# The seam between the graph stage and the expert stage: the last row tile's operand, the first expert lists and the first turns are put in another order

## The edit

The last row tile's period is taken out of VectorE's loop and written out: the first four `tokens` come ahead of both low halves, and `add_mask` and `add_high` come right behind the second low half and `head_scale`, ahead of the residual of tile 30, `rows_low` and `second_choice`. A second weight chunk goes into period 8, so that the chunks end one period earlier, and the lists of the first 6 expert tiles are loaded before that period's chunk work. On TensorE `x_turn(0, 0)` stands between the halves of the last u pass and `x_turn(0, 1)` behind it; `ranks(NQ - 2)` moves into the first hidden layer. The `xs` of the first two expert tiles lie in the weight staging buffer, since the usual place is still read by the last pass.

```diff
+        first_xs = [stage[:, 1, (1 - b) * CH // 2:(2 - b) * CH // 2].bitcast(F16) for b in range(2)]
...
+        def row_halves(m, b):
+
+            j = 2 * m + b
+            return first_xs[b] if isinstance(j, int) and j < 2 else xs[b]
+
         def chunks_of(t):
 
-            return [t] if t < 4 else [4, 5] if t == 4 else [t + 1] if t < NT - 1 else []
+            return [t] if t < 4 else [t + 1] if 4 < t < 8 else [t + 2] if 8 < t < NT - 2 else {4: [4, 5], 8: [9, 10]}.get(t, [])
...
# SyncE, in the loop over t
+                if t == NT - 2:
+                    sp.wait_ge(tiles_ready, 2)
+                    sp.wait_ge(table_put, 16 * (8 * EQ + 1))
+                    for j in range(EARLY):
+                        load_list(j // 2, j % 2)
                 for c in chunks_of(t):
                     sp.wait_ge(wlow_ready, c + 1)
                     if c >= HE * NCH:
                         store_split(c)
                     if c + 2 < NT:
                         load_w(c + 2)
-                if t == NT - 2:
-                    sp.wait_ge(tiles_ready, 2)
-                    sp.wait_ge(table_put, 16 * (8 * EQ + 1))
-                    for j in range(EARLY):
-                        load_list(j // 2, j % 2)
...
# ScalarE
-                act.activation(xs[b], early_xT if isinstance(j, int) and j < EARLY else xT[b],
+                if isinstance(j, int) and j < 2:
+                    act.wait_ge(wlow_ready, E * NCH)
+                act.activation(row_halves(m, b), early_xT if isinstance(j, int) and j < EARLY else xT[b],
                                ACT.Copy).then_inc(xs_ready, 1)
...
             x_parts(0, 0)
+            x_parts(0, 1)
             var_root(NPAIR - 1)
             hidden(0, 0)
             rows_high(NPAIR - 1)
             copy_turned(NPAIR - 1)
-            x_parts(0, 1)
             hidden(0, 1)
...
# VectorE
-            for t in range(NT):
+            for t in range(NT - 1):
                 if t > 0:
                     make_low(t, 0)
                 counts(t)
                 if t > 0:
                     make_low(t, 1)
-                if t == NT - 1:
-                    for j in range(4):
-                        tokens(j // 2, j % 2)
...
                 if t == NT - 3:
                     early_tiles()
+            for j in range(4):
+                tokens(j // 2, j % 2)
+            make_low(NT - 1, 0)
+            counts(NT - 1)
+            make_low(NT - 1, 1)
+            head_scale(NT - 1)
+            for h in range(2):
+                add_mask(NT - 1, h)
+            for h in range(2):
+                add_high(NT - 1, h)
+            residual(NT - 2)
+            rows_low(NPAIR - 2)
+            second_choice(NQ - 2)
             residual(NT - 1)
...
# TensorE
-            def u_pass(q, r):
+            def u_pass(q, r, between=None):
                 t, o = 4 * q + r, acc[r % 2][:, 0:D]
                 for h in range(2):
+                    if h == 1 and between:
+                        between()
                     wait(pe, u_ready, 2 * t + h + 1)
...
-            u_pass(NQ - 1, 3)
...
+            u_pass(NQ - 1, 3, between=lambda: x_turn(0, 0))
+            x_turn(0, 1)
             pe.wait_ge(tiles_ready, 2)
-            x_turn(0, 0)
-            ranks(NQ - 2)
-            hidden(0, 0)
+            hidden(0, 0, between=lambda: ranks(NQ - 2))
             turn(NPAIR - 1)
-            x_turn(0, 1)
             hidden(0, 1, between=lambda: router(NPAIR - 1, 1, NQ - 1))
```

More of the change, by code:

```diff
@@ L1276, in hidden @@
                         for c in range(DC):
-                            x_high, x_low = (xs[b][:, (h * DC + c) * TT:(h * DC + c + 1) * TT]
+                            x_high, x_low = (row_halves(m, b)[:, (h * DC + c) * TT:(h * DC + c + 1) * TT]
                                              for h in range(2))
```

## The computation

```python
# N=4096 rows, D=256, E=8 experts, K=2 per row, DFF=1024; all f32
mask = adj > 0
head = mask / max(sqrt(sum(mask, -1)), 1e-12)
inc  = adj + head
x1   = x + (inc @ layernorm(x)) / sum(inc, -1)
xn   = layernorm(x1)
p    = softmax(xn @ router_w.T)
w, i = top_k(p, 2);  w = w / (sum(w) + 1e-9)
h    = relu(xn @ w1[e].T + b1[e])          # for each expert e
o    = h @ w2[e].T + b2[e]
out  = x1 + sum over the row's two experts of w * o
```

## The kernel as it stood

| what | value |
|---|---|
| time, median of 3 | 972.63 us |
| profiled execution | 971.38 us, span 969.6 us |
| busy: PE, DVE, ACT, POOL | 910.2, 734.2, 625.4, 314.8 us |
| PE L1143, L1155, L1162, L1173 (four passes) | 119.9, 120.7, 120.4, 118.8 us |
| PE idle before L1173 (u pass), whole span | 6.2 us, ended by DVE L822 |
| PE busy and granted clock, 495 to 505 us | 10.00 us, 1.00 |
| the same, 505 to 515 us | 6.73 us, 1.00 |
| the same, 515 to 525 us | 6.12 us, 0.66 |
| the same, 525 to 535 us | 7.00 us, 1.00 |

### One profiled run, no edit

The page is one execution under the profiler, slowest core; times in us unless marked ns, Lnnn a source line. Parts: engine busy times, 40 slices in busy tenths (PEclk is TensorE's granted clock), DMA queues, the critical chain, the costliest instruction groups (busy, mean ns, idle before and its releaser), DMA issues.

```text
span 969.6 us, 24953 instructions
## 1 busy us (share of the span) xinstructions
PE 910.2 (94%) x8452; PEld 810.9 (84%) x8453; DVE 734.2 (76%) x1526; ACT 625.4 (64%) x834; POOL 314.8 (32%) x239
## 2 busy tenths in 40 slices
PE   0689999999999999999996998999999999999995
PEld 0478888888888888888885897999898999899994
DVE  5889999999999999999987755555556655555553
ACT  4799999999999999999962333443334433444331
POOL 1000001305022050310505554555445554555433
PEclk9899999999999999999998999999999999999998
DMA  9636568687877877688719943233222332233222
GB/s 340 238 113 231 202 195 269 156 296 194 276 254 186 292 211 268 220 220 284 215 65 341 256 69 57 45 49 52 51 43 44 49 53 48 43 49 49 54 33 33
DMA packets 63452, 148.93 MB, mean 154 GB/s; under 512 B 13872, under 2 KB 40752, under 8 KB 53552
## 3 DMA queue, kind: packets, MB, share of 16 engines
q1 hardware_dynamic: 46304, 127.54, 41.4%
q0 software_dynamic: 17104, 20.85, 13.1%
HBM read 116.25 MB, written 32.11 MB: 153 GB/s over the span
## 4 chain that ended last, share of the span: by engine, by line
PE 81%; DVE 7%; DMA 4%; ACT 3%; issue 3%; POOL 2%; SPq 1%; POOLq 0%; DVEq 0%; ACTq 0%
PE PS L1162 10%; PE PS L1155 10%; PE PS L1173 10%; PE PS L1143 10%; PE PS L1314 6%; PE PS L1280 6%; PE PS L1316 6%; PE PS L1282 6%; PE PS L1281 6%; PE PS L1315 6%; PE PS L1296 2%; DMA W<-w_split 1%; DMA W<-adj_u 1%; PE PS L1201 1%; DVE W L796 1%
## 5 line engine op out<-in xcount | busy, mean ns | idle before, releaser
L694 ACT ACTIVATE R<-PS,b 128x256 f32<-128x256 f32 x312 | 130.8, 470 | 254.6 <-PE PS L1282 254.1
L520 POOL DMA_INDIRECT out<-stage,dest x78 | 139.9, 1794 | 173.3 <-DVE stage L1033 137.2
L483 POOL DMA_INDIRECT table<-entry,slots x64 | 90.8, 1419 | 270.5 <-DVE slots L920 253.4
L1280 PE MATMUL PS<-R,W 128*128 128x256 f16 x624 | 170.1, 273 | 3.4 <-issue 2.2
L1314 PE MATMUL PS<-W,R 128*128 x624 | 170.1, 273 | 0.7 <-DVE R L1004 0.4
L1281 PE MATMUL PS<-R,W 128*128 128x256 f16 x624 | 170.1, 273 | 0.0
L1315 PE MATMUL PS<-W,R 128*128 x624 | 170.1, 273 | 0.0
L1282 PE MATMUL PS<-R,W 128*128 128x256 f16 x624 | 170.1, 273 | 0.0
L1316 PE MATMUL PS<-W,R 128*128 x624 | 170.1, 273 | 0.0
L796 DVE SCALAR_TENSOR_TENSOR W<-W 128x2048 f16<-128x2048 f32 x64 | 145.7, 2283 | 4.5 <-ACT W L588 4.2
L577 ACT ACTIVATE W<-W 128x2048 bf16<-128x2048 f32 x64 | 121.7, 1902 | 11.3 <-DMA W<-adj_u 11.2
(11 more groups left out here) (158 smaller groups left out, 1322.3 us busy)
## 6 DMA issues: line engine op xcount, KB each, us to landing
W<-adj_u SPq DMA_DIRECT2D x64, 1024.0 KB, 8.0
stage<-w_all SPq DMA_DIRECT2D x32, 512.0 KB, 5.0
W<-w_split SPq DMA_DIRECT2D x12, 1024.0 KB, 13.0
w_split<-stage_h SPq DMA_DIRECT2D x24, 256.0 KB, 3.2
w_split<-stage_l SPq DMA_DIRECT2D x24, 256.0 KB, 3.4
W<-x SPq DMA_DIRECT2D x4, 1024.0 KB, 10.5
x1t<-x SPq DMA_DIRECT2D x16, 256.0 KB, 2.8
xn_rows<-xnt_hl SPq DMA_DIRECT2D x16, 256.0 KB, 6.9
```

The source lines that it names most:

```text
L520: pool.indirect_dma_start(out, bass.IndirectOffsetOnAxis(dest[b][:, s:s + 1], 0), y_out[b][:, s, :], None, compute_op=ALU.add).then_inc(y_ ...
L1280: pe.matmul(o, w1h, x_high, start=(c == 0), stop=False)
```

## Forecast, written ahead of the run

VectorE was taken to bound the kernel for one row tile, TensorE the expert stage after. The terms 6.25 + 1.8 + 0.5 + 1.2 + 2.2 - 0.2 gave 11.8 us; forecast 961.0 us, range 959.0 to 965.0 us.

## On the chip

New time over old: 0.9957, so close to no change.

The changed kernel takes 968.55 us (median of 5 runs, 965.57 to 969.67), the kernel before 972.63 us (5 runs, 971.43 to 973.0). The ratio is 0.9957 with a 95% interval of 0.9941 to 0.9972: 4.1 us faster, where 11.6 us were forecast. The same kernel was timed once more in a later experiment: 965.04 us (4 runs, 962.8 to 966.31) beside 971.69 us for the kernel before, ratio 0.9932 (0.9914 to 0.995).

The account below looks back on a forecast made before the run.

Parts of the forecast that it names:

- The seam: From the last row tile into the expert stage: waits and slow clock removed there were to save 11.8 us in sum.
- 6.25 us of idle time before the last u pass: TensorE's wait until VectorE has written u, the operand of its last pass; claimed to vanish, 6.25 us.
- 1.8 us of slow clock: Last u pass took 5.49 us at granted clock 0.66, against 3.66 us one tile earlier; about 1.8 us to be saved.
- 0.5 us for the diagonal: Wait for the diagonal in the high pass; claimed to go, 0.5 us.
- the waits of 1.18 and 2.21 us ahead of two hidden layers: Turning the first two row groups inside and right behind the pass lets ScalarE copy early; both waits were to go.
- less 0.2 us: Deduction of about 0.2 us for a new wait of the last turn on the norm.
- the expert stage keeps the gain because TensorE bounds it: Expert stage behind the seam: TensorE bounds it, so it should keep the 11.8 us.
- its rival: Expert loads overlap the last scatter, lists land late, TensorE waits over 12 us before tile 6: about 974 us; unlikely (slower: 0.03).
- the early u is what gains: VectorE's last period: u complete about 8.1 us earlier, at 511.4 instead of 519.5 us, just before TensorE wants it.
- a second split in period 8 is free: Extra weight split, about 1.15 us, in row tile 8's period meets VectorE slack, as two in period 4 do.

## Review

### Why the prediction was wrong

The forecast was 961.0 us, 11.6 us faster; measured were 968.55 us against 972.63 us, and 965.04 us against 971.69 us in a second timing. The changed kernel has one profile from each timing, called the first and the second here.

**The seam was read rightly, but for 0.9 us.** The prediction added 6.25 us of idle time before the last u pass, 1.8 us of slow clock, 0.5 us for the diagonal, and the waits of 1.18 and 2.21 us ahead of two hidden layers, less 0.2 us: 11.8 us, of which the forecast time keeps 11.6. TensorE's position right behind the seam shows 10.9 us, the same in both profiles of the changed kernel. The first three terms came as forecast. The two waits did not vanish but shrank to 0.60 and 0.53 us, 0.9 us more than the 0.2 us that were deducted for them.

**The step that failed is that the expert stage keeps the gain because TensorE bounds it.** That is the main cause of the missing microseconds: 5.0 us were given back behind the seam in the first profile of the changed kernel and 2.1 us in the second. The weight loads of experts 2 to 7, 12 MB, keep the DMA engines busy for over 40 us. Counted from a fixed matmul of TensorE just ahead of the seam, they start 23.9 us on instead of 22.4 us in the kernel before (at 517.71 and 513.12 us of the profiles), because SyncE issues them behind the store of row pair 14, and the low halves of those rows are now written after the last u. TensorE and the small transfers moved forward by some 11 us. So the additions of the first results to `out`, the last scatter and the late lists fall into the tail of the loads: GpSimd waited 11.74 us for one addition to land (5.21 us before), its next gather stood behind it, and TensorE waited 2.99 us for tile 6 (0.77 us before), with a spell of slower clock after. Position by position, TensorE had 11.0 us in hand at tile 5, just before, and 6.0 us at the end of the span; in the second profile 10.9 and 8.8 us. With the twelve loads cut to an eighth, every tile computed with expert 0's weights and nothing changed in the order, the kernel took 960.38 us against 972.33 us: the addition was waited for 3.75 us, tile 6 for 0.80 us, and the end came 11.8 us earlier. Up to 0.9 us of that may be a gain of the cut itself, and the stores of the last row pair, issued behind the loads, moved with them. The Trainium skill, page "DMA: Bandwidth & Descriptors", section "Issuing engines are not separate DMA queues", states that transfers issued by SyncE, ScalarE or GpSimd run on the same 16 DMA engines and interleave. The traces agree: with the last of SyncE's transfers still running from 560 to 570 us (DMA share 0.93) GpSimd's addition was waited for 11.74 us, and with the loads cut (0.39) 3.75 us.

The prediction did name this mechanism as its rival, loads that do not start earlier and so delay the late lists, but priced it at all or nothing: over 12 us lost, or none because the lists had 5 us to spare. The 5 us were the slack of the lists alone; the additions to `out`, and the gather behind them in GpSimd's order, had not been looked at. In the first profile VectorE copied the list of tile 6 at 574.46 us, itself held up 4.47 us by the late addition, and the gather was issued only at 576.84 us, behind the additions. The true size was 5.0, 2.1 and 2.5 us in the three profiles with this seam and the full loads.

**That the early u is what gains was right in the sum and wrong in effect.** With VectorE's old order put back, TensorE waited 2.63 us for u, the clock stayed at 1.00, the loads started 17.4 us behind that fixed matmul instead of 23.9, tile 6 waited 0.80 us, and the kernel took 964.45 us, against 965.04 us for the changed kernel in its second timing, with overlapping intervals. The new order wins 2.9 us more at the seam and gives 2.1 to 5.0 us back behind it. What gains is the rest of the change. The new order of the weight splits alone, which also loads the first lists earlier, put into the kernel before, gave 967.95 us against 971.69 us, and 4.5 us at the seam. With the turns and the token copies moved as well, still in VectorE's old order, the seam gained 8.0 us: the waits ahead of the first two hidden layers went from 1.18 and 2.21 us to 0.69 and 0.53 us, and the halves of the last pass took 1.92 and 1.91 us where the whole had taken 5.33 us.

**That a second split in period 8 is free, because two in period 4 are, was unfounded.** The chunks of period 4 stay in SBUF, while those of period 8 are also stored to DRAM, 1 MB with the loads ahead of the next adjacency tiles. In the changed kernel ScalarE waited 3.63 and 2.61 us for an adjacency load of period 9 in the two profiles, and TensorE 1.21 and 0.18 us one period later. With the second split in period 5, whose chunks are not stored, neither wait was there (963.66 us). But of the other profiles with two splits in period 8, two had no such wait and two only 1.1 and 0.35 us. So this is a risk that varies by execution, worth 0 to 1.5 us, and that the stores cause it is not shown.

**What stays open.** The first profile also lost 1.7 us in the first two periods, with the granted clock at 0.66 from 56 to 61 us. The clock there was 1.00 in the second profile of the same kernel, in the one of the kernel before and in two of the other changed kernels, and 0.66 to 0.72 in three more. It varies between executions and is not shown to belong to the change. Together with period 10 it makes 3.2 us of the first profile. The two profiles of the changed kernel are 5.8 us apart (968.55 and 962.80 us): 3.0 us of that lie ahead of the fixed matmul and 2.8 us behind it. How the 3.5 us between the two medians divide can't be told, as the other executions have no profile. The changed kernel does vary more than the one before, 962.80 to 969.67 us over its nine executions against 970.6 to 973.0 us over 18.

### What to carry to other kernels

Time won on the bounding engine at a change of stage is kept only if the transfers of the next stage move forward by as much, or leave room for those that do; look up what the issuing engine waits for in front of its largest loads, and don't put that behind the work you hurry. List each small transfer (scatter, addition, list, gather) that will now fall into the large loads, with its issuing engine's order, since one that must land before the next is issued passes its delay on. And before calling an extra piece of work free since its like was free elsewhere, compare its transfers too, not only its engine time.

### What the runs showed of the hardware that was not expected

- Waits of nearly the same length had different effects on the clock. In the kernel before with the split order alone changed, TensorE waited 2.65 us in front of the last u pass, and the pass took 5.33 us at a granted clock of 0.83 over the 10 us from 510 us; in the changed kernel with VectorE's old order, which has a turn between the halves of the pass, it waited 2.63 us, and the first half took 1.92 us at 1.00. Each is one profile, so whether the kernel or the execution makes the difference is open: behind a wait of 2.19 us in front of a mask pass at 55.5 to 55.9 us, the same in all eight profiles, half a pass took 1.93 us in four of them and 2.56 to 3.53 us in the other four.
- The same small addition to `out` was waited for 3.6 to 5.2 us by GpSimd in the four profiles in which it was issued 51 to 55 us after the first expert load, and 8.5 to 11.7 us in the three in which this was 42 to 43 us. Some 10 us in the distance between the start of 12 MB of loads and a small transfer about doubled the wait for it.
